# Two orders of attention score products on TensorE, and an earlier place for the first softmax

## The edit

Three things change. In `scores` the loops over batches `q` and heads `h` are exchanged, so consecutive products write the two halves of partitions in turn. The scores of the first four slots are issued inside units 94 and 95, ahead of their product 4, and the softmax of the first two slots on VectorE and ScalarE inside unit 95; the first transpose comes ahead of the last product 3. For this the PSUM banks get other numbers, and single waits replace the common one on c11, c21 and c12.

```diff
+SCORE_BANK, PT_BANK, PV_BANK, WO_BANK = (7, 0), (3, 2), (5, 4), (1, 6)
...
-    return out
+    return [(use, (0, 7, 2, 3, 4, 5, 6, 1)[b]) for use, b in out]
...
 (ScalarE, units)
+                if n == NU - 1:
+                    exps(0)
                 if n >= 2:
                     copy_c11(n)
...
-            exps(0)
             exps(1)
             probs_t(0)
...
 (VectorE, units)
+                if n == NU - 1:
+                    scores(0)
+                    scores(1)
                 sum_c22(n)
+                if n == NU - 1:
+                    probs(0)
+                    probs(1)
                 sum_c21(n)
...
-            for s in range(2):
-                scores(s)
-                probs(s)
             scores(2)
...
 (TensorE)
+                if n >= NU - 2:
+                    scores(n - NU + 2)
                 product(n, 4)
+            probs_t(0)
             product(NU - 1, 3)
...
             def scores(r):
                 for s in (2 * r, 2 * r + 1):
...
                     if s == 0:
-                        pe.wait_ge(act_c11, NU)
+                        pe.wait_ge(act_xo, PAIRS)
+                    if s == 2:
+                        pe.wait_ge(act_c11, NU - 1)
...
-                    for q in range(2):
-                        cols = slice(p * P + q * S, p * P + (q + 1) * S)
-                        for h in range(HG):
-                            o = (s % 2 * HG + h) * S
-                            mm = pe.matmul(bank[r % 2][q * S:(q + 1) * S, o:o + S],
+                    for h in range(HG):
+                        o = (s % 2 * HG + h) * S
+                        for q in range(2):
+                            cols = slice(p * P + q * S, p * P + (q + 1) * S)
+                            mm = pe.matmul(bank[SCORE_BANK[r % 2]][q * S:(q + 1) * S, o:o + S],
                                            qt[it % 2][:, h, cols], kt[it % 2][:, h, cols], start=True, stop=True)
                 mm.then_inc(pe_score, 1)
...
             def probs_t(s):
                 pe.wait_ge(dve_p, s + 1)
                 if s == 0:
-                    pe.wait_ge(dve_c21, NU)
-                    pe.wait_ge(dve_c12, NU)
+                    pe.wait_ge(dve_c21, NU - 1)
+                if s == 1:
+                    pe.wait_ge(dve_u2, NU)
...
             def attend(s):
...
-                if s >= 2:
+                if s == 0:
+                    pe.wait_ge(dve_c12, NU - 1)
+                elif s == 1:
+                    pe.wait_ge(dve_c21, NU)
+                else:
                     pe.wait_ge(dve_clo, s - 1)
...
             def project_out(s, hs):
...
-                    if s >= 2:
+                    if s == 0:
+                        pe.wait_ge(act_c11, NU)
+                    elif s == 1:
+                        pe.wait_ge(dve_c12, NU)
+                    else:
                         pe.wait_ge(dve_wo, s - 1)
...
-            scores(0)
-            scores(1)
-            probs_t(0)
             for s in range(SLOTS + 1):
                 if s + 1 < SLOTS:
                     probs_t(s + 1)
                 if s < SLOTS:
                     attend(s)
                 if s % 2 and s + 3 < SLOTS:
                     scores((s + 3) // 2)
                 if s:
                     project_out(s - 1, range(HG))
```

More of the change, by code:

```diff
@@ L414, in bank_free @@
                 bk = f_bank[use]
-                return (dve_s, dve_s, act_pt, act_pt, dve_clo, dve_clo, dve_wo, dve_wo)[bk], SLOTS
+                return (dve_s, dve_wo, act_pt, act_pt, dve_clo, dve_clo, dve_wo, dve_s)[bk], SLOTS
             if b[0] in ("x", "t", "out"):
@@ L797, in copy_c11, with exps, probs_t, chi @@
                 act.activation(o_c["c11"][n % 2][:, :], bank[n % 2][:, :], ACT.Copy).then_inc(act_c11, 1)
+            def exps(s):
+                act.wait_ge(dve_max, s + 1)
+                if s >= 2:
+                    act.wait_ge(dve_p, s - 1)
+                for h in range(HG):
+                    e = act.activation(ex[s % 2][:, h, :], sc[s % 2][:, h, :], ACT.Exp,
+                                       bias=negmax[s % 2][:, h:h + 1], scale=1.0,
+                                       accum_out=rsum[s % 2][:, h:h + 1])
+                e.then_inc(act_exp, 1)
+            def probs_t(s):
+                act.wait_ge(pe_pt, s + 1)
+                if s == 0:
+                    act.wait_ge(pool_zero, 2)
+                if s >= 2:
+                    act.wait_ge(pe_pv, s - 1)
+                for h in range(2):
+                    rows = slice(h * S, (h + 1) * S)
+                    e = act.activation(pt[s % 2][rows, :, :, h, :],
+                                       bank[PT_BANK[s % 2]][rows, 0:2 * P].rearrange("p (r b q) -> p r b q", r=2, b=2),
+                                       ACT.Copy)
+                e.then_inc(act_pt, 1)
+            def chi(s):
+                act.wait_ge(pe_pv, s + 1)
+                if s == 0:
+                    act.wait_ge(dve_c12, NU)
+                if s >= 2:
+                    act.wait_ge(pe_wo, s - 1)
+                act.activation(cxo[s % 2][0][:, :, :].rearrange("p h t -> p (h t)"), bank[PV_BANK[s % 2]][:, :],
+                               ACT.Copy).then_inc(act_chi, 1)
             hi_part(0, 0)
@@ L837, in _ @@
                     act.activation(gate[:, :], gate_in[:, :], ACT.Tanh).then_inc(act_gate, 1)
-            def exps(s):
-                act.wait_ge(dve_max, s + 1)
-                if s >= 2:
-                    act.wait_ge(dve_p, s - 1)
-                for h in range(HG):
[L844 to L852, removed]
-                if s >= 2:
[L854 to L869, removed]
             def hi_piece(n):
@@ L1048, in masks, with scores, probs @@
                 dve.tensor_reduce(valid[:, :], mask_in[:, :, :], AX.X, ALU.max).then_inc(dve_mask, 1)
+            def scores(s):
+                dve.wait_ge(pe_score, s // 2 + 1)
+                dve.wait_ge(pool_bm, s + 1)
+                if s == 0:
+                    dve.wait_ge(act_whi, 2 * len(JOBS))
+                if s >= 2:
+                    dve.wait_ge(act_exp, s - 1)
+                b = bank[SCORE_BANK[s // 2 % 2]][:, s % 2 * HG * S:(s % 2 + 1) * HG * S]
+                dve.scalar_tensor_tensor(out=sc[s % 2][:, :, :], in0=b.rearrange("p (h k) -> p h k", h=HG),
+                                         scalar=SCALE, in1=bm[s % 2][:, :, :],
+                                         op0=ALU.mult, op1=ALU.add).then_inc(dve_s, 1)
+                dve.wait_ge(dve_s, s + 1)
+                dve.tensor_reduce(negmax[s % 2][:, :], sc[s % 2][:, :, :], AX.X, ALU.max, negate=True)\
+                    .then_inc(dve_max, 1)
+            def probs(s):
+                it, p = divmod(s, PPH)
+                tile = PPH * (it // G) + p
+                dve.wait_ge(act_exp, s + 1)
+                a = link(dve.reciprocal(rinv[s % 2][:, :], rsum[s % 2][:, :]))
+                after(a)
+                if s >= 2:
+                    dve.wait_ge(pe_pt, s - 1)
+                dve.scalar_tensor_tensor(
+                    out=pb[s % 2][:, :, :], in0=ex[s % 2][:, :, :], scalar=valid[:, tile:tile + 1],
+                    in1=rinv[s % 2][:, :].unsqueeze(2).broadcast_to([P, HG, S]),
+                    op0=ALU.mult, op1=ALU.mult).then_inc(dve_p, 1)
             token_lo(0, 0, 0)
@@ L1107, in split @@
                                              in1=r, op0=ALU.mult, op1=ALU.add).then_inc(dve_lo, 1)
[L1109 to L1135, removed]
             def clo(s):
@@ L1139, in clo @@
                 hi, lo = (t[:, :, :].rearrange("p h t -> p (h t)") for t in cxo[s % 2])
-                dve.tensor_tensor(lo, bank[4 + s % 2][:, :], hi.bitcast(F32), ALU.subtract).then_inc(dve_clo, 1)
+                dve.tensor_tensor(lo, bank[PV_BANK[s % 2]][:, :], hi.bitcast(F32), ALU.subtract).then_inc(dve_clo, 1)
             def add_wo(s):
@@ L1145, in add_wo @@
                 dve.wait_ge(pe_wo, s + 1)
-                b = bank[6 + s % 2][:, :]
+                b = bank[WO_BANK[s % 2]][:, :]
                 if it % G == 0:
@@ L1395, in product, with scores @@
                 mm.then_inc(pe_p[m], 1)
+            def scores(r):
+                for s in (2 * r, 2 * r + 1):
+                    it, p = divmod(s, PPH)
+                    if p == 0:
+                        pe.wait_ge(*loaded(kt_in, it))
+                        pe.wait_ge(*loaded(qt_in, it))
+                    if s == 0:
+                        pe.wait_ge(act_xo, PAIRS)
+                    if s == 2:
+                        pe.wait_ge(act_c11, NU - 1)
+                    if r >= 2 and s % 2 == 0:
+                        pe.wait_ge(dve_s, 2 * r - 2)
+                    for h in range(HG):
+                        o = (s % 2 * HG + h) * S
+                        for q in range(2):
+                            cols = slice(p * P + q * S, p * P + (q + 1) * S)
```

(69 more changed lines are left out.)

## The program it belongs to

```python
q = (layernorm(x) @ Wq).reshape(32, 64, 32, 128)
k = (ctx @ Wk).reshape(32, 64, 32, 128)
v = (ctx @ Wv).reshape(32, 64, 32, 128)
score = einsum('bqhd,bkhd->bhqk', q, k) / sqrt(128) + position_bias
score = where(mask, score, -inf)
probs = where(mask, softmax(score), 0)
ctx = einsum('bhqk,bkhd->bqhd', probs, v).reshape(32, 64, 4096)
x = x + tanh(g_xattn) * (ctx @ Wo)
x = x + tanh(g_ffn) * ffn(layernorm(x))     # x @ c1.T @ c2.T picks one of each 32 rows of w1, w2
```

## The kernel as it stood

| | |
|---|---|
| median of 3 runs | 1974.2 us (1974.19 to 1976.07) |
| profiled execution, its own time | 1973.85 us |
| span of the profile | 1971.7 us |
| TensorE busy | 1928.0 us, 98% |
| VectorE busy | 1083.7 us, 55% |
| ScalarE busy | 769.1 us, 39% |
| POOL busy | 972.4 us, 49% |
| granted TensorE clock, mean | 0.99 |

### Profiler output for the unedited kernel

How to read it: one execution, slowest core, us unless ns; L and a number is a source line. 1 busy time by engine, 2 the same in 40 slices (tenths; PEclk the granted TensorE clock), 3 DMA queues, 4 the chain that set the end, 5 groups by cost and what they waited for, 6 DMA issues and landing times. The chain is left out here.

```text
span 1971.7 us, 32380 instructions
## 1 busy us (share of the span) xinstructions
PE 1928.0 (98%) x12220; PEld 1673.1 (85%) x12220; DVE 1083.7 (55%) x1748; ACT 769.1 (39%) x1963; POOL 972.4 (49%) x772
## 2 busy tenths in 40 slices
PE   7999999999999999999899999999999979999999
PEld 5999988899988888888788888888888857888887
DVE  5334465333355553334356565766556786767763
ACT  4232333322233333333365655565565632222221
POOL 7767688766688787787322223222223342121110
PEclk8999999999999999999899999999999989999999
DMA  4555665554454555577597767887776431000000
GB/s 145 186 183 166 194 207 191 184 170 150 153 188 172 189 189 170 170 267 229 218 245 267 216 181 272 250 241 255 233 197 198 126 108 48 22 22 22 22 22 17
DMA packets 185578, 329.54 MB, mean 167 GB/s; under 512 B 11856, under 2 KB 118480, under 8 KB 176464
## 3 DMA queue, kind: packets, MB, share of 16 engines
q1 hardware_dynamic: 185424, 327.47, 52.2%
HBM read 214.17 MB, written 113.25 MB: 166 GB/s over the span
## 5 line engine op out<-in xcount | busy, mean ns | idle before, releaser
L1348 PE MATMUL bank<-tokens_hi,wkq_hi 128*128 128x512 f32 x896 | 351.7, 392 | 12.0 <-DVE tokens_lo L979 10.3
L1350 PE MATMUL bank<-tokens_hi,wkq_lo 128*128 128x512 f32 x896 | 350.2, 391 | 0.0
L1349 PE MATMUL bank<-tokens_lo,wkq_hi 128*128 128x512 f32 x896 | 350.2, 391 | 0.0
L664 POOL TENSOR_TENSOR wkq_lo<-raw_wkq,wkq_hi 128x768 fp32r<-128x768 f32 (+1 forms) x128 | 287.8, 2268 | 122.1 <-ACT wkq_hi L773 121.9
L1348 PE MATMUL bank<-wv_s_hi,tokens_hi 128*128 128x256 f32 x896 | 254.3, 284 | 1.5 <-POOL wv_s_lo L664 1.5
L1350 PE MATMUL bank<-wv_s_hi,tokens_lo 128*128 128x256 f32 x896 | 253.5, 283 | 0.0
L1349 PE MATMUL bank<-wv_s_lo,tokens_hi 128*128 128x256 f32 x896 | 253.5, 283 | 0.0
L687 POOL TENSOR_TENSOR bias_mask<-bias_in,mask_add 128x256 f32<-128x256 f32 x128 | 87.0, 680 | 306.7 <-DVE scores L1117 306.7
L1348 PE MATMUL bank<-wo_hi,attn_t_hi 128*128 128x512 f32 x512 | 213.1, 416 | 0.0
L1348 PEld LDWEIGHTS bank<-tokens_hi,wkq_hi 128*128 128x128 f32 x896 | 169.1, 189 | 49.2 <-DVE tokens_lo L979 11.7
L1350 PE MATMUL bank<-wo_hi,attn_t_lo 128*128 128x512 f32 x512 | 201.6, 394 | 0.0
(11 more groups left out here) (115 smaller groups left out, 3918.0 us busy)
## 6 DMA issues: line engine op xcount, KB each, us to landing
k_t<-c SPq DMA_DIRECT2D x128, 256.0 KB, 2.4
v_by_head<-c SPq DMA_DIRECT2D x128, 256.0 KB, 2.2
q_t<-c SPq DMA_DIRECT2D x128, 256.0 KB, 2.2
kt<-k_t SPq DMA_DIRECT2D x16, 2048.0 KB, 8.4
qt<-q_t SPq DMA_DIRECT2D x16, 2048.0 KB, 13.2
v<-v_by_head SPq DMA_DIRECT2D x64, 512.0 KB, 9.5
raw_wkq<-in_wk SPq DMA_DIRECT2D x32, 512.0 KB, 4.1
raw_wv<-in_wv SPq DMA_DIRECT2D x16, 1024.0 KB, 5.7
```

The lines of the kernel that those rows point to most:

```text
L664: pool.tensor_tensor(lo, job_raw(r)[:, a:b, :], hi.bitcast(F32), ALU.subtract)\
L1348: pe.matmul(o, a[0], b[0], start=first_mm, stop=False, skip_group_check=not grouped)
L1349: pe.matmul(o, a[0], b[1], start=False, stop=False, skip_group_check=not grouped)
L1350: return pe.matmul(o, a[1], b[0], start=False, stop=last_mm, skip_group_check=not grouped)
```

## A guess before measuring

The prediction took TensorE to set the pace in the attention stage; 22 us from the score rounds plus 3 us from the stage's start make 25 us, 1974.2 to about 1949 us, range 1932 to 1967 us.

## On the chip

The edit saved 1.5% of the run time.

The changed kernel takes 1945.15 us (median of 4 runs, 1943.1 to 1945.24) against 1975.13 us before (4 runs, 1974.19 to 1977.67): ratio 0.9849, 95% interval 0.9837 to 0.9861. The forecast was 1949 us.

The account below looks back on a forecast made before the run.

Parts of the forecast that it names:

- TensorE sets the pace, so work taken from its queue comes off the span: Attention stage, steady state: nothing holds TensorE up, so what its queue loses in work, the span loses.
- The halves already overlapped before, but only where the order changed from one to the other: Score products before the change: 32 instructions at 70 ns would be 2.24 us; measured 1.47 us, so halves overlap at switches.
- A round would fall by 0.35 us, to 16 x 70 ns = 1.12 us, 22 us in all: Score rounds with halves in turn: 16 instructions a half at 70 ns, 0.35 us less a round over 64 rounds.
- The start of the stage would give 3 us: Start of attention stage: three waits, 6.0 us, shrink to about 2.5 us at slot 2; 3 us gained, clock included.
- One wait of that length might lower the clock again: Start of attention stage: slot 2's remaining wait, about 2.5 us, may lower the granted clock again; allowed for in the 3 us.
- The danger, weight loads that lose their cover when the halves change each time, 2002 us: Score products: weight loads uncovered, some 15 ns an instruction, 31 us, less the 3 us: 2002 us; slower had chance 0.06.
- New bank numbers move nothing: Renamed buffers in the changed kernel: claimed to have no effect on the time.

## Looking back

### Why the prediction was right, and where it was off

The main cause of the result: the score products of the two batches of a slot use different halves of TensorE's array, and issued in turn they run at the same time. A round of 32 instructions fell from 1.47 to 1.08 us, 64 x 0.39 = 25 us of the 30 us. With the loops exchanged alone, in the kernel before, the round took the same 1.08 us and the kernel 1952.05 us against 1973.8, 21.8 us less; in its trace the attention stage alone was 23.7 us shorter. With only the earlier place of the first softmax the kernel took 1969.52 us, 4.3 us less. In the traces the whole change gave 30.7 us, 2.7 us more than 23.7 and 4.3 us together: 1.5 us because the clock did not fall in the changed kernel's profile, and 3 x 0.39 = 1.2 us because the loops exchanged alone save nothing in the first three rounds, where TensorE waits for the softmax.

- **TensorE sets the pace, so work taken from its queue comes off the span.** Right. TensorE was at 98% before and after; its busy time fell by 27.7 us and the span by 30.7 us, the rest being less waiting.
- **The halves already overlapped before, but only where the order changed from one to the other.** Right. With 16, 8, 4 and 2 instructions in a row on a half the round took 1.83, 1.47, 1.13 and 1.08 us. On one half an instruction starts every 58 ns, in turn one starts every 29 ns on average. The other half began when three instructions were still ahead of it, so one change of halves hides about 0.17 to 0.18 us. With 8 in a row the first five of a round ran alone, with 4 in a row only the first ran ahead, by 13 ns. The Trainium skill, TensorEngine Tiling (Array Packing), section Key Properties, says that different tiles can load weights and multiply in parallel; the starts at 58 and 29 ns agree. How much of it is had was decided by the issue order.
- **A round would fall by 0.35 us, to 16 x 70 ns = 1.12 us, 22 us in all.** The mechanism was right, the term a little small: it fell by 0.39 us, to 1.08 us, 25 us in all. That 1.12 us came so near is in part luck, as two errors nearly cancel. The 70 ns were the mean of the first four distances of a round, of which the first is 107 ns and the others 58 ns; and the 0.15 us from the last start to the next product was left out. With them a half's 16 instructions take 0.11 + 14 x 0.058 + 0.15 = 1.07 us.
- **The start of the stage would give 3 us.** This was the mis-sized term: in the profiled execution it gave 5.7 us, and with only the place changed 4.3 us in the median. The remaining wait of slot 2 was read well (2.5 us forecast, 2.66 us measured), so the waits alone gave 6.0 - 2.66 = 3.3 us. But the slow clock behind the three waits had a price of its own, and the 3 us, less than the 6.0 - 2.5 us of the waits, left nothing for it. With TensorE kept busy through the waits of the kernel before, slot 3 came 1.9 us earlier at a clock of 1.00; that is what the lower clock cost. 3.3 + 1.9 = 5.2 us of the 5.7 us; the last 0.5 us has no run of its own.
- **One wait of that length might lower the clock again.** Half right. In the changed kernel's profile it did not (1.00 from 975 to 985 us), nor with 16 instructions in a row on a half; with the old order of the loops and the same wait of 2.66 us it did (0.83), and with 4 in a row as well. It cost 1.5 us there. Which of the two comes was not controlled here. The other three executions of the changed kernel took 2 us more than the profiled one, at a mean clock of 0.992 in place of 0.993; they may have met the lower clock there, which no trace of them shows.
- **The danger, weight loads that lose their cover when the halves change each time, 2002 us.** It did not come. A change of halves saved time in every order that was run, and the busy time of the weight loads fell as well, from 1673.1 to 1645.5 us. The 15 ns an instruction that it was priced with is in no row or run.
- **New bank numbers move nothing.** Right as far as seen: with the new numbers and the old order the round was 1.47 us, as before.

### What to carry to other kernels

Where small products write different partition halves of PSUM, issue them in turn: the order alone made 1.47 us into 1.08 us, with no instruction fewer. To find such a place, count how many instructions start in a stretch, and compare a stretch where the halves alternate with one where they do not; the durations (222 ns in both) and TensorE's busy share (98% before and after) did not show it. At a border between stages that TensorE crosses waiting, add to the waits the work behind them that runs at the lower clock: here 1.9 us beside 3.3 us.

### What the runs showed of the hardware

- Overlap of the halves reaches only a little way in the order: the other half began while three instructions were ahead of it, about 0.17 to 0.18 us at a change of halves, three distances of 58 ns. Two instructions in a row to a half are enough (1.08 us a round) and four nearly so (1.13 us), 8 and 16 are not (1.47 and 1.83 us). Whether the weight load or the multiplication of a half sets its 58 ns, and what limits the reach to three, no run separates.
- The same idle stretch of 2.66 us at the same place was followed by a granted clock of 1.00 (2.4 GHz) in two profiles and of 0.83 (a part of the 10 us at the lower level, 1.2 GHz) in two others, which moved the work behind it by 1.5 us. In all four it was TensorE's only wait for another engine between 500 and 985 us of the span. The Trainium skill, TensorE: Matmul & The Clock Gate, section What's actually happening, says that the gate's counting runs free of the kernel, so that where a change falls varies; these four profiles agree with that, but do not prove it.
